# Adjacency counts: slot fills in 20 parts between the stores, and zeros and row numbers by DMA

## What was changed

The fills are no longer six large transfers ahead of the stores; each tensor's 70 rows a partition are cut into ten parts of seven rows, and one part follows the stores of every four windows, in the first 80 windows. After the 80th window the same queue copies the zeros of R to ACC in two transfers (SBUF to SBUF) and loads WHERE from a new input, `places`. GpSimd's memset and tensor_tensor are gone. R holds 128x6656 f32 of zeros.

```diff
--- before.py
+++ after.py
@@ -726,11 +726,11 @@
         evicted, stored, zeros_out = sem("evicted"), [sem(f"stored{b}") for b in range(TURN)], sem("zeros_out")
         mostall, bound = sb("most_all", [P, 4]), sb("bound", [P, 4])
         all_ready, root_ready = sem("most_all_ready"), sem("root_ready")
-        fills = []
-        for name in ("slots_in", "slots_out"):
-            slots = a[name].rearrange("(p r) d -> p r d", p=P)
-            rows = slots.shape[1]
-            fills += [slots[:, lo:min(lo + NT + 1, rows), :] for lo in range(0, rows, NT + 1)]
+        slots = [a[name].rearrange("(p r) d -> p r d", p=P) for name in ("slots_in", "slots_out")]
+        TURNS = NW // TURN
+        FILLS = 2 * TURNS // 5
+        assert slots[0].shape[1] % FILLS == 0
+        PART = slots[0].shape[1] // FILLS
         block = s.enter_context(nc.Block())
 
         def over_windows(eng, step_of):
@@ -748,17 +748,27 @@
 
         @block.sync
         def _(sp):
-            for part in fills:
-                sp.dma_start(part, k["R"][:, 0:part.shape[1], :]).then_inc(zeros_out, 16)
-
             def window(w, b, i):
                 sp.wait_ge(evicted, w + 3)
                 sp.dma_start(a["adj"][at(w)].rearrange("o q d s -> (o q d) s"), out[b][:]).then_inc(stored[b], 16)
 
-            over_windows(sp, window)
+            for s_ in range(2):
+                with sp.Fori(FILLS * s_, FILLS * (s_ + 1)) as i:
+                    for b in range(TURN):
+                        window(TURN * i + b, b, i)
+                    sp.dma_start(slots[s_][:, at(PART * i - PART * FILLS * s_, PART), :],
+                                 k["R"][:, 0:PART, :]).then_inc(zeros_out, 16)
+            zeros, sums = (t[:].rearrange("p n c -> p (n c)") for t in (k["R"], k["ACC"]))
+            over = sums.shape[1] - zeros.shape[1]
+            sp.dma_start(sums[:, over:], zeros).then_inc(zeros_out, 16)
+            sp.dma_start(sums[:, 0:over], zeros[:, 0:over]).then_inc(zeros_out, 16)
+            sp.dma_start(k["WHERE"][:].rearrange("p n c -> p (n c)"), a["places"]).then_inc(zeros_out, 16)
+            with sp.Fori(2 * FILLS, TURNS) as i:
+                for b in range(TURN):
+                    window(TURN * i + b, b, i)
             for b in range(TURN):
-                sp.wait_ge(stored[b], 16 * (NW // TURN) + 16)
-            sp.wait_ge(zeros_out, 16 * len(fills))
+                sp.wait_ge(stored[b], 16 * TURNS + 16)
+            sp.wait_ge(zeros_out, 16 * (2 * FILLS + 3))
 
         @block.vector
         def _(dve):
@@ -802,10 +812,6 @@
         @block.gpsimd
         def _(pool):
             pool.partition_all_reduce(mostall[:], k["MOST"][:], P, ALL_MAX).then_inc(all_ready, 1)
-            pool.memset(k["ACC"][:], 0.0)
-            wide = [P, NT + 1, P]
-            pool.tensor_tensor(k["WHERE"][:], C[:, C_IOTA:C_IOTA + P].unsqueeze(1).to_broadcast(wide),
-                               C[:, C_WBASE:C_WBASE + NT + 1].unsqueeze(2).to_broadcast(wide), ALU.add)
 
         @block.tensor
         def _(pe):
@@ -3536,6 +3542,7 @@
     return {
         "consts": constants(), "edge_consts": edge_constants(),
         "counting": np.broadcast_to(np.arange(QS, dtype=np.float16), (P, QS)).copy(),
+        "places": np.broadcast_to(np.arange((NT + 1) * P, dtype=np.float32), (P, (NT + 1) * P)).copy(),
         "x": np.concatenate([i["x"], np.zeros((NT * P - N, D), i["x"].dtype)]),
         "src": edges(i["src"], 0), "dst": edges(i["dst"], PAD_DST), "edge_weight1": edges(i["edge_weight1"], 0),
         "w_qkv": chunks(np.concatenate([i["L0_gnn_Wq"], i["L0_gnn_Wk"], i["L0_gnn_Wv"]], axis=1)),
```

## What the kernel has to compute

```python
edge_index = jnp.stack([src, dst])
x = x + _L0_gnn_ref(_layernorm(x, axis=-1), edge_weight1, src, dst, ...)   # attention over the edges
x = x + _L0_ffn_ref(_layernorm(x, axis=-1)[None], ...)[0]                  # experts
...
def _gnn_layer(x, row, col, W, b, g, beta):
    neigh = x[col]
    agg = jax.ops.segment_sum(neigh, row, num_segments=n)   # = counts @ x
    deg = jax.ops.segment_sum(jnp.ones((row.shape[0],), x.dtype), row, num_segments=n)
    ...
```

## Baseline

| what | value |
|---|---|
| time, median of 3 runs | 2382.39 us (2377.96 to 2386.71) |
| profiled execution: its own time / its span | 2377.68 / 2375.9 us |
| mean granted TensorE clock | 0.945 |
| busy: PE, DVE, ACT, POOL | 86%, 60%, 52%, 36% |
| counting stage, first window to last eviction | 98.66 to 408.4 us of the span |
| DVE L777, the key comparisons | 106.0 us in 99 records, mean 1071 ns |
| DVE L781, the one-hot rows | 185.1 us in 500, mean 437 ns |
| POOL L805 zeros, L807 row numbers | 5.9 and 5.7 us |
| ACT L859, evictions: idle before them on a DMA | 11.2 us |

### Its profile

How to read it: one execution, slowest core, us unless ns; L and a number is a source line. 1 busy time by engine, 2 the same in 40 slices (tenths; PEclk the granted TensorE clock), 3 DMA queues, 4 the chain that set the end, 5 groups by cost and what they waited for, 6 DMA issues and landing times. The chain is left out here.

```text
span 2375.9 us, 46775 instructions
## 1 busy us (share of the span) xinstructions
PE 2044.1 (86%) x10923; PEld 1623.6 (68%) x10924; DVE 1424.4 (60%) x3240; ACT 1238.3 (52%) x2554; POOL 850.9 (36%) x859
## 2 busy tenths in 40 slices
PE   7768887688888888869997396699999979999995
PEld 4434444466666666648886385699999867888885
DVE  8679998799999999883444534457425354111111
ACT  3369998677777777722323244355555433222221
POOL 4400000677777777502000567450131313031233
PEclk9889999899999999989996698799999989999998
DMA  4541121577777777610000576434334445565664
GB/s 162 225 201 75 76 76 74 162 211 210 210 210 211 210 210 210 173 52 2 2 2 1 199 226 179 123 102 130 109 102 123 145 167 186 194 219 200 219 224 151
DMA packets 152022, 354.08 MB, mean 149 GB/s; under 512 B 23298, under 2 KB 106695, under 8 KB 147335
## 3 DMA queue, kind: packets, MB, share of 16 engines
q1 hardware_dynamic: 95896, 197.12, 24.7%
q0 software_dynamic: 45520, 145.80, 21.6%
q10 hardware_dynamic: 10528, 10.23, 1.3%
HBM read 275.05 MB, written 78.00 MB: 149 GB/s over the span
## 5 line engine op out<-in xcount | busy, mean ns | idle before, releaser
L949 POOL DMA_INDIRECT kv_pair<-kv,gather_idx x448 | 431.4, 963 | 147.7 <-issue 112.5
L3326 PE MATMUL ge_p<-ge_y_high,ge_counts_wide 128*128 128x256 f32 (+1 forms) x1250 | 321.2, 296 | 3.7 <-ACT ge_counts_wide L2617 1.7
L1058 PE MATMUL p_edge_q<-QX_kept,onehot_turned 128*128 x904 | 262.3, 413 | 64.7 <-ACT onehot_turned L1021 64.3
L3326 PE MATMUL ge_p<-ge_y_low,ge_counts_wide 128*128 128x256 f32 (+1 forms) x1250 | 305.8, 284 | 0.0
L1058 PEld LDWEIGHTS p_edge_q<-QX_kept,onehot_turned 128*128 128x128 f32 x904 | 154.3, 190 | 169.6 <-issue 154.6
L3326 PEld LDWEIGHTS ge_p<-ge_y_high,ge_counts_wide 128*128 128x128 f32 x1250 | 240.3, 192 | 7.7 <-DVE R_kept L2822 2.4
L830 PE MATMUL adj_p<-adj_onehot_src,adj_onehot_key 128*128 128x416 f16 x1200 | 236.3, 348 | 10.3 <-DVE adj_onehot_src L781 5.3
L3326 PEld LDWEIGHTS ge_p<-ge_y_low,ge_counts_wide 128*128 128x128 f32 x1250 | 240.7, 193 | 1.3
L1066 PE MATMUL p_sums<-R_kept 128*128 128x265 f32 x896 | 237.4, 387 | 0.0
L3452 PE MATMUL ge_p<-ge_y,ge_pack 128*128 128x256 f32 x928 | 210.2, 385 | 9.9 <-ACT ge_column_sums L2715 6.2
L2617 ACT CAST ge_counts_wide<-ge_counts 128x1664 fp32r<-128x1664 uint16 (+1 forms) x100 | 152.6, 1527 | 122.6 <-PE ge_p L3326 122.6
(11 more groups left out here) (597 smaller groups left out, 3860.0 us busy)
## 6 DMA issues: line engine op xcount, KB each, us to landing
ge_pack<-experts SPq DMA_DIRECT2D x29, 2052.0 KB, 8.8
ge_counts<-adj SPq DMA_DIRECT2D x400, 104.0 KB, 2.3
adj<-adj_counts SPq DMA_DIRECT2D x100, 208.0 KB, 1.9
experts_rows<-slots_in SPq DMA_DIRECT2D x30, 256.0 KB, 3.1
ge_column_sums<-slots_in SPq DMA_DIRECT2D x30, 256.0 KB, 6.2
slots_out<-experts_y ACTq DMA_DIRECT2D x29, 256.0 KB, 2.6
kv_pair<-kv,gather_idx POOLq DMA_INDIRECT x448, 3.7
slots_in<-R_kept SPq DMA_DIRECT2D x2, 3328.0 KB, 13.2
```

What stands on the lines that cost most here:

```text
L949: pool.indirect_dma_start(kv[r][:, j, :], None, a["kv"], bass.IndirectOffsetOnAxis(ap=idx[r][:, j:j + 1], axis=0)).then_inc(kv_in[r], 16)
L1058: mm = pe.matmul(pQ[q][:, j, 0:QW], oht[q][:, j, :], QX[:, at(w), :].squeeze(1), start=True, stop=True)
L3326: mm = pe.matmul(bank[:, off:off + D], wide[parity][:, j * P:(j + 1) * P], part[:, at(m), :].squeeze(1), start=opening and off == 0 and pa ...
```

## On the chip

New time over old: 1.0054, so slower.

The changed kernel takes 2392.32 us (median of 10 runs, 2387.16 to 2398.43) against 2378.02 us (median of 10, 2375.44 to 2386.71): ratio 1.0054, 95% interval 1.0039 to 1.0068. It is slower by about 0.5%, where 2367 us had been forecast. (The 2382.39 us that stand for the kernel before further up are a median of three.) Its profiled execution took 2386.31 us with a span of 2384.5 us, against 2377.68 and 2375.9 us before; the mean granted clock was 0.948 against 0.945.

A forecast was written before the change was run, and what follows sets the result against it. VectorE was taken to set the pace at the counting stage's start, held up by GpSimd and then the late first store. 18.5 us gained less 3 given back is 15.5, so 2367 us, range 2358 to 2377.

The forecast's parts named there:

- the first store lies behind the fills: Start of counting stage: first store behind 18.35 MB of fills, fifth eviction waits 11.25 us, VectorE idles 10.93 us; change removes this.
- the ninth at 129 us: Counting stage: from the fourth window at 2.8 us each, the ninth begins near 129 instead of 147.4, 18.5 us gained.
- the fourth window stay at 114.6 us: Very start of counting stage: unchanged, as ScalarE awaits the all-reduce and TensorE is at half clock until about 115 us.
- GpSimd holds VectorE up by 9 us: Start of counting stage: GpSimd's zeros and row numbers slow VectorE's comparisons, 9 us of VectorE, which sets the pace there.
- the parts should be hidden: Stores of every four windows: each 0.92 MB part takes some 2.1 us, and a store has 11 us to land.
- 3 us are given back after the 80th window: After the 80th window: 6.15 MB ahead of the next store take 14 us at 441 GB/s; 2 to 3 us waiting.
- a copy within SBUF at a quarter of the rate: After the 80th window, strongest counter-case: evictions stop about 27 us, time about 2391 us; slower was given 0.03.

## Afterwards

### Why the prediction was wrong

The change spread the zeros that the kernel writes to DRAM ahead of all stores (18.35 MB) over 20 parts, one after the stores of every four windows, and moved GpSimd's zeros and row numbers to the DMA queue after the 80th window. The forecast was 15.5 us gained; 14.3 us were lost.

The main cause of the slower time: each of the 20 parts of 896 KB, read from SBUF, delays the register loads of table values that ScalarE makes before each window. While a part is in flight the two loads take 1.63 us in place of 0.56, and the eviction of 0.83 us that runs meanwhile had no room left to hide the difference. By its waits ScalarE sets the pace of the stage, so a turn (four windows) rises from 11.31 to about 12.4 us: 20.1 us over 18 turns, more than the 19.6 us won at the start. Two changes to the kernel show it. With one of the two loads worked out from the loop's counter instead, on all three engines that make it, turns with a part are as short as those without (10.6 us), and the same change is then 13.9 us faster (2353.2 against 2367.1 us) where it had been 14.3 us slower. With the parts' zeros read from DRAM, the rest unchanged, a turn is back at 11.3 to 11.4 us (one at 11.6) and the kernel took 2365.9 us in its one run, 14.6 us below the kernel before.

Point by point:

- That the first store lies behind the fills and the fifth eviction therefore waits 11 us, and that this goes: right. From the first window to the ninth the stage takes 28.4 us in place of 48.7. The forecast put the ninth at 129 us, and it came at 125.3: it had the fourth window stay at 114.6 us, but the stage began 1.7 us earlier and the fourth window at 111.0, and TensorE's granted clock was 0.99 between 110 and 120 us where it had been 0.71.
- That GpSimd holds VectorE up by 9 us: the 9 us are in the trace, but they are not a loss of their own. With the fills still ahead of the stores, taking GpSimd's work away left the first two turns at 44.4 us (44.3 before). With the fills in parts and GpSimd's work kept, they took 29.1 us against 24.7 without it: worth 4.4 us. The Trainium skill ("SBUF — State Buffer", section "Who interferes with whom") says that VectorE and GpSimd share one pair of SBUF ports, under an exclusive lock. The trace agrees that VectorE is held up: five comparisons took 5.56 us beside the memset, and 1.81 in the run where the fills are in flight but GpSimd is idle.
- That a part is 2.1 us of transfer and a store has 11 us to land, so that the parts should be hidden, at no cost: this is the step that failed. The stores were hidden, as said; no eviction waited for one in turns 2 to 20. But the sum asked only which store comes late, and not what else a part in flight slows: about 1.1 us a part, put at nothing. The evidence stood in the trace of the kernel before. While the six fills were in flight, ScalarE's loads of the first table value took 981 to 992 ns, against 276 to 288 ns later (each line: count, shortest/median/longest ns, first and last start):

```profile
L694 ACTq TENSOR_LOAD <-WTAB_kept x4: 981/986/992, 110.3 to 125.9; - x4
...
L694 ACTq TENSOR_LOAD <-WTAB_kept x35: 276/279/288, 201.3 to 297.5; - x35
```

ScalarE was busy 47.5 of 50 us in the quiet stretch (250 to 300 us), so that it had nothing left to hide 1 us in.

- That 3 us are given back after the 80th window: mis-sized. Turns 21 and 22 lost 10.3 us in the changed kernel, and 8.6 us with the zeros and row numbers by DMA as the only change. A late store is 4.3 us of it: the queue moved 275 GB/s there and not 441, and the row numbers landed 21.5 us after the zeros were issued, where 5.2 MB at 441 GB/s are 12. The other 6.0 us are again ScalarE's gaps at the loads, the last part's among them, with 1.75 us in two windows running.
- That a copy within SBUF at a quarter of the rate (110 GB/s) would stop the evictions for 27 us and give about 2391 us: the time came out near that, at 2392.3, by coincidence. The queue kept 275 GB/s and the evictions stopped for 4.3 us; most of the loss came from the parts.

Though the 3 us were mis-sized too, the failed step alone turns the outcome round: with it nearly gone, in the one run with the zeros from DRAM, the change gained 14.6 us.

The Trainium skill's page "SBUF — State Buffer", in its section "SBUF: two separate sides", says that a DMA and an engine's compute access use different ports and can't slow each other. For the engines' operands the traces agree: the key comparison takes 1.02 us beside a part and without one. The register loads are not such an access: beside a part they took about three times as long. The Trainium skill's page "Runtime: NRT & Kernel Launch", section "Instruction fetch mechanics", gives about 200 ns a register for TENSOR_LOAD, the instruction that makes these loads, as an uncached round trip; the page has loads from HBM in view. Here, from SBUF, the measurement decides: a quiet one took 271 to 316 ns, and one under the fills or the zeros mostly 930 to 1340 ns.

### What to carry to other kernels

Before background transfers are spread over a loop, look at what its engines load into registers from SBUF on each pass, and how much room the pacing engine has left to hide it. Here the room was used up by two quiet loads (0.56 us), so that the 1.06 us that a part added were paid in full. A large block of transfers at the front can be cheaper than the same bytes spread out, since it slows only the few passes that it overlaps: with the spread parts as the only change the kernel took 2387.1 us against 2380.7. If they are spread, take a load out of the loop, where its value can be had otherwise (here only because each window has one chunk): that was worth 0.72 us a turn even when all is quiet, and turned the change from 14.3 us lost to 13.9 us gained. Or read the zeros from DRAM (one run, 2365.9 us). Where two hold-ups overlap, as GpSimd's and the late store's did here, the gain of removing one must be read with the other still there.

### What the runs showed of the hardware

- A register load from SBUF takes about 280 ns for ScalarE and 295 to 316 ns for VectorE and TensorE in quiet. Beside a part of 896 KB read from SBUF most took 760 to 920 ns, and beside a copy within SBUF and a load into it most took 0.93 to 1.34 us. With a part going from DRAM to DRAM, 271 GB/s in all, one took 277 ns.
- Zeros from SBUF to DRAM moved at 426 to 441 GB/s in blocks of up to 3.4 MB; the copy within SBUF and the load of the row numbers moved at 275 GB/s, a few stores among them.
